# Relative products in the two row halves of TensorE, and V's second token tile moved behind the first scores

### Which function is being tuned?

```python
xn = _ln(x, ln1_w, ln1_b)
...
qkv = xw.reshape(Bw, N, C) @ qkv_w + qkv_b
...
attn = jnp.einsum('bhnd,bhmd->bhnm', q * scale, k)
idx = jnp.arange(WS)[:, None] - jnp.arange(WS)[None, :] + (WS - 1)
Rh = rel_pos_h[idx]
Rw = rel_pos_w[idx]
rq = q.reshape(Bw, NH, WS, WS, HD)
rel_h = jnp.einsum('bnhwc,hkc->bnhwk', rq, Rh)
rel_w = jnp.einsum('bnhwc,wkc->bnhwk', rq, Rw)
attn = (attn.reshape(Bw, NH, WS, WS, WS, WS) + rel_h[..., :, None] + rel_w[..., None, :]).reshape(Bw, NH, N, N)
attn = jax.nn.softmax(attn, axis=-1)
out = jnp.einsum('bhnm,bhmd->bhnd', attn, v)
```

### What was edited?

The products with the tables of relative positions are now done for even and odd heads by separate matmuls: even heads have their Q in rows 0 to 63, odd heads in rows 64 to 127, the tables lie in both halves, and each matmul contracts over 64 rows and writes the results of 6 heads to a bank of its own. Four blocks of tokens replace seven. All four blocks and the products of the padding come before the first scores; V of the second token tile comes after the first two scores. The bounds of the padding move from VectorE to GpSimd, V's copy goes behind that of the padding's products, and the order of the score tiles is by groups of four. In layer one, K is no longer spread over zeroed tiles: its stacks are copied whole, and scores contract over 64 rows. Numbers of `keep_clock` matmuls change in several places, and one of the transposed scores' banks takes another turn.

```diff
...
-ROWS_A_BANK = 3
+ROWS_A_BANK = 6
...
-WARM = {"load": (14, 0), "qkv": (2, 1), "stack": (2, 0), "scores": (0, 2), "rel": (0, 2), "maxima": (0, 0),
-        "last_values": (0, 0), "outputs": (2, 2), "normalised": (3, 3), "proj": (3, 3), "norm": (9, 9), "hidden": (1, 2),
+WARM = {"load": (14, 0), "qkv": (2, 1), "stack": (2, 0), "scores": (2, 2), "rel": (0, 1), "pads": (0, 2), "tokens": (0, 3), "maxima": (0, 0),
+        "last_values": (0, 0), "outputs": (2, 2), "normalised": (2, 2), "proj": (1, 1), "norm": (9, 9), "hidden": (3, 2),
         "next": (9, 0)}
 
...
-        KP = sb("KP", [P, NH, NT], F32R)
-        QP = QT[:, 0:PAIRS, :]
+        QP, KP = QT[:, 0:PAIRS, :], QT[:, PAIRS:NH, :]
...
-        REL_BANKS, PREL_BANK = (2, 4, 5, 6, 2, 4, 5), 7
-        S_BANKS, ST_BANKS, O_BANK, OT_BANK, MT_BANK = (0, 1, 2), (3, 4, 7), (5, 5, 3), 6, 6
+        S_BANKS, ST_BANKS, O_BANK, OT_BANK, MT_BANK = (0, 1, 2), (4, 7, 3), (5, 5, 3), 6, 6
...
-            if l == 0 and keys == 0:
-                return [None] if (b % 2 == 0) == act else []
             if l == 0:
-                return [0] if act else [1]
+                return [None] if ((b + keys) % 2 == 0) == act else []
             if b == N_STACK - 1:
                 return [0, 1] if act == (keys == 0) else []
             return [0] if act else [1]
...
-        def rel_block(b):
-            full = -(-WS // ROWS_A_BANK)
-            if b < full:
-                rows = min(ROWS_A_BANK, WS - ROWS_A_BANK * b)
-                return ROWS_A_BANK * b * WS, rows * WS
-            return (NM, NG0) if b == full else (NM + NG0, NR)
-
-        N_REL = len(REL_BANKS)
-        TILES = (tuple((i, t) for i in range(PAIRS) for t in range(2)),
-                 ((0, 0), (1, 0), (2, 0), (0, 1), (1, 1), (2, 1)) + tuple((i, t) for i in range(3, PAIRS) for t in range(2)))
-        GROUP_DONE = [[max(u for u, (i, _) in enumerate(tiles) if i // 2 == g) + 1 for g in range(GROUPS)]
-                      for tiles in TILES]
+        WA = ROWS_A_BANK * WS
+        REL_BLOCKS = (((2 * WA, 2 * WS, WS, 2 * ROWS_A_BANK), (NM, NG0, W - WS, 0)), ((NM + NG0, NR, W, 0),),
+                      ((WA, WA, WS, ROWS_A_BANK),), ((0, WA, WS, 0),))
+        REL_BANKS, PREL_BANK = ((4, 5), (6, 2), (0, 1), (4, 5)), 7
+        N_REL = 2 * len(REL_BLOCKS)
+        TILES = [[(2 * (u // 4) + u % 2, first if u % 4 < 2 else 1 - first) for u in range(2 * PAIRS)]
+                 for first in range(2)]
 
         def put_bank(l, keys, b, part, copy):
 
             src = bank[STACK_BANKS[keys][b]][:].rearrange("p (m t) -> p m t", m=2)
             if part is None:
-                return copy(QP[:, 2 * b:2 * b + 2, :], src)
-            if l == 0:
-                rows = slice(ST * part, ST * part + ST)
-                return copy(KP[rows, GROUP * b + part:GROUP * b + GROUP:2, :], src[rows])
-            return copy((KT if keys else QT)[0:ST, GROUP * b + part:GROUP * b + GROUP:2, :],
+                return copy((KP if keys else QP)[:, 2 * b:2 * b + 2, :], src)
+            return copy((KT if keys else QT)[ST * part:ST * part + ST, GROUP * b + part:GROUP * b + GROUP:2, :],
                         src[ST * part:ST * part + ST])
...
+        def rel_views(n):
+
+            k, odd = n // 2, n % 2
+            at, size = REL_BLOCKS[k][0][0], sum(part[1] for part in REL_BLOCKS[k])
+            src = bank[REL_BANKS[k][odd]][0:RB, 0:PAIRS * size]
+            first = ST * (1 - odd)
+            views = [QT[r:r + RB, odd:NH:2, at:at + size] for r in (first, first + RB)]
+            return *views, src.rearrange("p (t h) -> p h t", h=PAIRS)
...
                 else:
-                    for b in range(5):
-                        relative_low(b)
+                    for n in range(N_REL):
+                        relative_low(n)
+                    padding_maxima()
                     maxima(1, 0)
-                    relative_low(5)
                     maxima(1, 1)
-                    relative_low(6)
-                    for u in range(2, 5):
+                    padding_limits()
+                    for u in range(2, 2 * PAIRS):
                         maxima(1, u)
-                    padding_maxima()
-                    padding_limits()
-                    padded_maxima(0)
-                    for u in range(5, 2 * PAIRS):
-                        maxima(1, u)
+                        if u % 4 == 1 or u == 2:
+                            padded_maxima(u // 4)
                         if u == 6:
                             padding_exp_sums()
-                        if u + 1 in GROUP_DONE[1]:
-                            padded_maxima(GROUP_DONE[1].index(u + 1))
...
+                    for n in range(N_REL):
+                        relative_high(n)
                     act.wait_ge(prel_mm, 1)
-                    copy(PREL[:], bank[PREL_BANK][:, 0:NH * PW].rearrange("p (h j) -> p h j", h=NH)).then_inc(prel_put, 1)
+                    copy(PREL[ST:P], bank[PREL_BANK][ST:P, 0:NH * PW].rearrange("p (h j) -> p h j", h=NH))\
+                        .then_inc(prel_put, 1)
+                    values(1)
                     maxima_rows(0)
                     act.wait_ge(pc_sub, 1)
-                    a.activation(ED[:], D[:], ACT.Exp).then_inc(pc_exp, 1)
...
+            def padding_bounds():
+
+                pool.wait_ge(xb_done, 3)
+                pool.wait_ge(pc_max, 1)
+                for c, (a, b) in enumerate(CLASSES):
+                    last = g_.tensor_tensor(PB[ST:P, :, c], Mx[ST:P, a, :, 0], Mx[ST:P, b, :, 1], ALU.add)
+                last.then_inc(pc_add, 1)
+                pool.wait_ge(pc_add, 1)
+                g_.tensor_tensor(PS[ST:P], PB[ST:P], PREL[ST:P, :, RB:RB + 3], ALU.add).then_inc(pc_bound, 1)
...
-                pool.wait_ge(pc_bound, 1)
-                g_.tensor_tensor(by_parity(PD, g), by_parity(PS, g),
-                                 maxima_cols(pmax[1], g).bitcast(F32).unsqueeze(3).broadcast_to([P, 2, 2, 3]), ALU.add)\
-                    .then_inc(pd_done, 1)
+                g_.tensor_tensor(by_parity(PD, g)[ST:P], by_parity(PS, g)[ST:P],
+                                 maxima_cols(pmax[1], g)[ST:P].bitcast(F32).unsqueeze(3).broadcast_to([ST, 2, 2, 3]),
+                                 ALU.add).then_inc(pd_done, 1)
...
-            for odd in range(2):
-                last = g_.memset(KP[ST * odd:ST * odd + ST, 1 - odd:NH:2, :].bitcast(F32), 0.0)
-            last.then_inc(keys_cleared, 1)
-            pool.wait_ge(keys_cleared, 1)
+                g_.tensor_tensor(pw[1][ST:P, g, 1, :], PC[ST:P, h, 1], pexp[ST:P, h, 2], ALU.add).then_inc(pw_done, 1)
...
-            g_.memset(QT[ST:P, PAIRS:NH, :].bitcast(F32), 0.0).then_inc(rows_cleared, 1)
-            pool.wait_ge(rows_cleared, 1)
-            g_.memset(RW[ST:P].bitcast(F32), 0.0).then_inc(rows_cleared, 1)
-            pool.wait_ge(rows_cleared, 2)
-            g_.dma_start(RW[0:ST], d["rw"]).then_inc(in_["rh"], 16)
+            for r in (0, ST):
+                g_.dma_start(RW[r:r + ST], d["rw"]).then_inc(in_["rh"], 16)
             g_.dma_start(WH[1][:], d["w11"]).then_inc(in_["wh1"], 16)
-            g_.dma_start(KT[ST:P], d["hot"].unsqueeze(1).broadcast_to([P - ST, NH, NT])).then_inc(in_["hot"], 16)
+            for odd in range(2):
+                rows = slice(ST * (1 - odd), ST * (1 - odd) + ST)
+                g_.dma_start(KT[rows, odd:NH:2, :], d["hot"].unsqueeze(1).broadcast_to([ST, PAIRS, NT])).then_inc(in_["hot"], 16)
...
+            padding_bounds()
             padding_differences()
             padding_sums()
...
-            def relative_products():
-                wait_put(pe, 1, 0, N_STACK)
-                pe.wait_ge(rw_split, 1)
-                pe.wait_ge(rows_cleared, 2)
-                full = N_REL - 2
-                for b in range(N_REL):
-                    k = REL_BANKS[b]
-                    if b >= 4:
-                        pe.wait_ge(rel_low, b - 3)
-                    elif k in STACK_BANKS[1]:
-                        wait_put(pe, 1, 1, STACK_BANKS[1].index(k) + 1)
-                    elif k in QK_BANK:
-                        pe.wait_ge(low[1], 2 + QK_BANK.index(k) + 1)
-                    at, n = rel_block(b)
-                    width = WS if b < full else W - WS if b == full else W
-                    first = ROWS_A_BANK * b if b < full else 0
-                    o = bank[k][0:RB, 0:NH * n].rearrange("p (r j h) -> p r j h", j=width, h=NH)
-                    q = QT[:, :, at:at + n].rearrange("p h (r j) -> p r j h", j=width)
-
-                    for r in range(n // width):
-                        mm(o[:, r], RW[:, (first + r) % WS, :], q[:, r], start=r == 0, stop=False)
-                    for c in range(min(width, WS)):
-                        last = mm(o[:, :, c::WS, :], RW[:, WS + c, :], q[:, :, c::WS, :], start=False,
-                                  stop=c == min(width, WS) - 1)
-                    last.then_inc(rel_mm, 1)
```

(134 more changed lines are left out.)

25 lines of the change are left out of this document (8 added, 17 removed).

### What does the profiler show before the change?

How to read it: one execution, slowest core, us unless ns; L and a number is a source line. 1 busy time by engine, 2 the same in 40 slices (tenths; PEclk the granted TensorE clock), 3 DMA queues, 4 the chain that set the end, 5 groups by cost and what they waited for, 6 DMA issues and landing times.

```text
span 114.9 us, 2019 instructions; the slowest of 8 cores (110.2 to 114.9 us)
## 1 busy us (share of the span) xinstructions
PE 100.6 (88%) x766; PEld 86.8 (76%) x766; DVE 59.1 (51%) x163; ACT 47.0 (41%) x98; POOL 41.6 (36%) x57
## 2 busy tenths in 40 slices
PE   6999776999979977999799999792899979988991
PEld 6986664897658856999559898591898647866990
DVE  6645969857133666005627935847754133465001
ACT  0522772066646023345356745301259646014430
POOL 7598589999993070000700000003012220070000
PEclk9999999589999997699999999965569999999999
DMA  3879999999920000000000000000000000000002
GB/s 71 226 105 326 335 267 230 264 293 315 260 40 6 0 0 0 0 0 6 0 3 0 0 6 0 0 0 0 0 6 3 0 0 0 6 0 0 0 0 69
DMA packets 3701, 8.13 MB, mean 71 GB/s; under 512 B 362, under 2 KB 2154, under 8 KB 3692
## 3 DMA queue, kind: packets, MB, share of 16 engines
q1 hardware_dynamic: 2318, 5.61, 20.0%
q0 software_dynamic: 1008, 1.80, 7.4%
q10 hardware_dynamic: 366, 0.59, 1.8%
HBM read 7.81 MB, written 0.20 MB: 70 GB/s over the span
## 4 chain that ended last, share of the span: by engine, by line
PE 74%; DVE 15%; issue 3%; ACT 2%; POOL 2%; POOLq 0%; DVEq 0%
PE bank L1060 11%; PE bank L1053 7%; PE bank L1042 7%; PE bank L968 6%; PE bank L932 6%; PE bank L969 6%; PE bank L826 3%; PE bank L852 3%; PE bank L827 3%; PE bank L880 3%; PE bank L987 3%; PE bank L882 3%; ACT QT L558 2%; PE bank L1026 2%; POOL rstd L686 2%
## 5 line engine op out<-in xcount | busy, mean ns | idle before, releaser
L1060 PE MATMUL bank<-ones 128*128 128x128 f32 x146 | 23.0, 308 | 1.1 <-DVE ones L485 1.1
L1060 PEld LDWEIGHTS bank<-ones 128*128 128x128 f32 x146 | 20.9, 218 | 2.2 <-issue 1.1
L619 ACT ACTIVATE PT<-bank 128x452 f32<-128x452 f32 x24 | 12.5, 550 | 11.9 <-PE bank L969 11.8
L407 DVE TENSOR_REDUCE smax<-bank 128x2 f32<-128x392 f32 (+1 forms) x24 | 14.2, 624 | 5.3 <-PE bank L932 5.2
L686 POOL TENSOR_TENSOR rstd<-veps,half 128x1 f32<-128x1 f32 x8 | 4.3, 552 | 26.5 <-DVE veps L326 26.5
L969 PE MATMUL bank<-mT,ONE 128*128 128x196 f32 (+1 forms) x48 | 13.4, 306 | 0.0
L969 PEld LDWEIGHTS bank<-mT,ONE 128*128 128x128 f32 x48 | 10.5, 220 | 0.0
L564 ACT ACTIVATE XG<-bank,consts 128x128 f32<-128x128 f32 (+1 forms) x8 | 3.5, 454 | 15.3 <-PE bank L821 15.3
L558 ACT ACTIVATE QT<-bank 64x512 fp32r<-64x512 f32 (+4 forms) x13 | 6.9, 554 | 6.8 <-PE bank L882 5.0
L1042 PE MATMUL bank<-XH,WH 128*128 128x256 f32 x24 | 8.5, 356 | 1.3 <-DVE XH L463 1.2
L1053 PE MATMUL bank<-W,GT 128*128 128x192 f32 x48 | 9.6, 337 | 0.0
(11 more groups left out here) (129 smaller groups left out, 213.7 us busy)
## 6 DMA issues: line engine op xcount, KB each, us to landing
W<-in_w SPq DMA_DIRECT2D x2, 768.0 KB, 13.6
W<-in_w SPq DMA_DIRECT2D x2, 576.0 KB, 15.8
bias<-in_bias SPq DMA_DIRECT2D x2, 384.0 KB, 11.6
WH<-in_w POOLq DMA_DIRECT2D x1, 768.0 KB, 12.4
KT<-in_hot POOLq DMA_DIRECT2D x1, 768.0 KB, 22.0
WP<-in_wproj SPq DMA_DIRECT2D x2, 192.0 KB, 11.0
WQ<-in_wqkv ACTq DMA_DIRECT2D x1, 288.0 KB
WQ<-in_wqkv SPq DMA_DIRECT2D x1, 288.0 KB
```

The costliest lines, as they stand in the source:

```text
L407: v.tensor_reduce(smax[t][l][:, i // 2, ODD * (i % 2):ODD * (i % 2) + 2], bank[S_BANKS[u % 3]][:, 0:2 * keys].rearrange("p (h k) -> p h k" ...
L619: a.activation(PT[:, h, :], bank[ST_BANKS[h % len(ST_BANKS)]][:, 0:SROW], ACT.Exp).then_inc(p_exp, 1)
L1060: mm(bank[k][:, at:at + P], ones[:], ones[:], start=True, stop=True)
```

### How fast was the old version?

| what | value |
| --- | --- |
| time, median of 3 runs | 116.79 us (116.36 to 117.24) |
| the profiled execution, its own time | 116.93 us |
| its span (slowest core, first to last instruction) | 114.9 us |
| span of the cores | 110.2 to 114.9 us |
| TensorE matmul busy | 100.6 us (88%) |
| VectorE busy | 59.1 us (51%) |
| ScalarE busy | 47.0 us (41%) |
| GpSimd busy | 41.6 us (36%) |
| share of TensorE in the chain that ended last | 74% |
| share of VectorE in that chain | 15% |

### Faster or slower?

New time over old: 0.947, so faster.

The changed kernel takes 112.58 us (median of 4 runs, 110.85 to 114.46) beside 117.02 us for the kernel before (4 runs, 116.36 to 117.89). The ratio is 0.947, with a 95% interval of 0.932 to 0.961: faster. In two of the four executions of the changed kernel (114.21 and 114.46 us) one die of the chip ran at a lower clock than the other; the ratio leaves these two out, so that 110.85 and 110.95 us remain for it, while the medians here are over all executions. The profiled execution took 110.85 us, with a span of 109.0 us on its slowest core, core 2.

The account below looks back on a forecast made before the run. TensorE was taken to bound the kernel in layer two's relative stage, followed by a waiting stretch at clock 0.55. Savings of 3.0 us there, 0.6, 0.7 and 0.7 sum to 5.0, giving 111.8 us, between 108.8 and 115.2.

Parts of the forecast that it names:

- Layer two's stage of relative products and padding: Layer two, relative products, padding and their maxima: all gains and give-backs there together save 3.0 us.
- K's copies: Layer one: three half-tile copies of K, 1.92 us on VectorE, become fewer whole copies shared with ScalarE, saving 0.6 us.
- The relative products: Layer two: 176 matmuls in 88 pairs on separate row halves take 3.9 us if overlapping, saving 2.8; counted as 2.0.
- Its price if they do not overlap: Layer two's relative products: without overlapping row halves they take 7.7 us instead of 6.7, part of the slower case.
- The fillers between the blocks: Layer two's relative stage: fewer clock fillers between blocks save about 0.7 us.
- V and the scores: Layer two: they leave the relative stage but must still be done; no gain counted.
- The padding: Layer two: if the fillers hold the clock, the 2.17 us of padding products halve, saving 1.1 us.
- The padding's maxima: Layer two: they come earlier, no longer queued behind score maxima, saving perhaps 0.8 us.
- The bounds on GpSimd: Layer two's padding: moving the bounds to GpSimd gives back perhaps 1.0 us.
- one more score maximum: Layer two, after the first transpose of the maxima: one more score maximum remains there, giving back 0.6 us.
- The perceptron at full clock: Layer one: two more fillers ahead may lift the clock from 0.81, 9.00 us becoming about 7.3; 0.7 of 1.7 counted.
- Fewer fillers around the projection: Both layers: three fillers before the second projection become one, two before the other transpose; 0.7 us saved over both.

### Why the prediction came out, and where its terms did not

The prediction was 111.8 us, 5.0 less than before; the measured time is 112.58 beside 117.02, 4.4 less, and in the profiled executions the mean over 8 cores fell by 6.1. The sum is better than its terms. Layer two's stage of relative products and padding was to give 3.0 us; with the attention behind it, up to the projection, it gave 7.2. K's copies, fillers and the perceptron were to give the other 2.0, most of it in layer one; layer one lost 1.3 instead. The largest of these misses are two changes of the granted clock that the prediction did not have, one of -1.8 us in layer two and one of +2.6 in layer one. That the misses nearly cancelled is luck.

**Main cause.** The kernel is faster because the products with the tables of relative positions run as matmuls over 64 rows that alternate between the two row halves, and such neighbours work at the same time: 3.89 us instead of 6.74 in the chain. With the same matmuls issued one half after the other they took 7.84 us, the last two of four blocks at about half the clock, and the kernel took 119.45 us: the whole gain is lost, 4.4 us of it in this stage and 2.6 us in the next, where the clock then stood near half. In the first block, where both orders had the full clock, the order alone made it 2.27 us instead of 1.32. The Trainium skill tells of such an overlap as well ("TensorE: Matmul & The Clock Gate", section Packing small matmuls): small matmuls at different tile positions run concurrently in the same array. The trace agrees, at 1.7 times in that first block. For at most 64 rows the Trainium skill ("TensorEngine Tiling (Array Packing)", section Theoretical Speedup) gives "Up to 2×". The 1.7 times lie below that.

**The relative products.** The prediction estimated 3.9 us if the halves overlap, and counted 2.0 of the 2.8 us saved because no row of before showed that they do. They do, and the full 2.85 came. Its price if they do not overlap, 7.7 us, looks right beside the 7.84 that one half after the other took, but that is luck: two of the four blocks ran at about half the clock. At the factor of 1.7 that the full clock showed it would be about 6.7 us, an estimate from the 3.89, and so no more than the 6.74 of before.

**The fillers between the blocks.** Fewer of them were to save 0.7 us; three pairs of 0.52 us became three single ones of 0.42 us, so 0.3 was saved, and two new ones ahead of the padding's products took 0.64. A single filler between blocks of 64-row matmuls costs nearly as much as a pair does in the projection (0.44 us).

**V and the scores.** The prediction moved them out of the stage without a gain. They took 0.73 and 0.64 us there, and behind the relative products they fell into time that was spent waiting: with V alone put back between the blocks, the stretch of the relative products grew by 0.66 us and the one behind it stayed at 6.29. So V's new place is worth some 0.7 us that the sum did not have.

**The padding.** The matmuls for it were to halve with the clock, by 1.1 us. The clock did rise from 0.55 to 1.00 in this stretch, but they went from 2.17 to 1.50 us, so only 0.7. The padding's maxima were to come 0.8 us earlier, no longer queued behind score maxima, and they did: they began 1.37 us after these matmuls before and 0.58 us afterwards. The bounds on GpSimd were to cost 1.0. They ran while VectorE took two score maxima (1.07 us), and at most the 0.25 us of waiting behind these is theirs: the add of 36 elements (PS) took 0.25 us on GpSimd, over 64 partitions, and had taken 0.56 on VectorE, over 128. In the chain of the kernel before, the score maximum, the padding's maxima and the bounds were in line on VectorE:

```profile
78.01 0.69 DVE smax L407
78.73 0.57 DVE Mx L380 x2
79.33 0.45 DVE PB L387 x3
79.80 0.57 DVE PS L390
```

**Behind the first transpose of the maxima.** The prediction gave 0.6 us back there for one more score maximum. The stretch to the projection got 1.8 us shorter instead, 18.49 to 16.70: before, the clock stood at half into this stretch on all 8 cores, afterwards on none. This is the term that was missing on the good side. The fillers do not explain it: without the eight in layer two's relative stage the clock fell on all 8 cores ahead of the transpose, and yet this stretch took 16.75 us. They hardly pay either: taking them out shortened the stretch of the relative products by 1.20 us and lengthened the next by 1.53. Which part of the change brings the clock back in time was not isolated.

**Layer one.** K's copies were to save 0.6 us and saved 0.7. The perceptron at full clock was to save 0.7 and saved 0.6 in the mean, all of it on three of the eight cores; the others had the full clock there before. Fewer fillers around the projection were to save 0.7 in both layers and saved about 0.25 in each, because a copy of 0.49 us on VectorE now ends last there. What failed is the silent assumption that the scores over 64 rows cost nothing: the attention of layer one went from 17.71 to 20.27 us, with the clock at half for long on all 8 cores though TensorE was busy 22.33 of 23.6 us on the slowest. With 128 rows put back, and the zeroed tile and copies of K that belong to them, this stretch took 17.30 us in both executions. That did not make a faster kernel (112.41 and 112.62 us), and layer two then lost its clock on 7 of 8 cores each time; in the mean over cores these executions were 0.8 and 1.3 us longer than those of the changed kernel. So no measured time shows a gain or a loss from the change of layer one, and the gain is layer two's. What couples the two layers' clocks stays open.

### What carries over to other kernels?

Many small matmuls over 64 rows are worth splitting into two row halves if neighbours in the instruction stream alternate between the halves and, as here, write to banks of their own: at the full clock the order alone took a block of 64 such matmuls from 2.27 us to 1.32. Half rows alone are no gain: in layer one's scores, whose neighbours mostly lie on the same half, the attention took 20.27 us with 64 rows and 17.30 with 128, so the clock has to be read before and after. And it should be compared stage by stage over all cores: here a shorter layer one came with a fall of the clock in layer two on 7 of 8 cores, twice.

### What did the runs show of the hardware that was not expected?

- The clock fell while TensorE was busy nearly without a gap. With the halves in turn, the engine ran 64-row matmuls and fillers at a granted clock of 1.00, or 2.4 GHz, from 67.2 to 71.6 us, busy for 4.35 of 4.40 us. Then the clock fell with no pause: 71.5 to 76.6 us are busy for 5.10 of 5.10 us at 0.51, about 1.2 GHz. The Trainium skill ("TensorE: Matmul & The Clock Gate", section The HAM clock gate) tells it as a matter of how busy the engine has recently been. This trace does not agree with that if busy means the share of time in which the profile shows a matmul running.
- The same eight cores, with the same instructions, differ: with 128 rows in layer one, one core of 8 kept the clock in layer two and finished its span in 103.7 us, while the others took 106.8 to 109.2.
- One filler between two blocks of 64-row matmuls takes 0.42 us, while two together elsewhere take 0.44. With V put back ahead of the third block, the filler behind V, which like V runs over more than 64 rows, took 0.22 us; so the other 0.2 us goes with the change from 64-row matmuls. The Trainium skill ("TensorEngine Tiling (Array Packing)", section Key Properties) states that a change of the tiling mode drains the array. The difference fits that, but no run here took it apart.
